# Output projection, layer norm and routing scores of the second layer, rewritten

## The edit

The weights of the projection are loaded in the phase two ahead, into space that is no longer read, and the tokens' routing vectors as columns. At the start of the phase VectorE multiplies weights and bias by the gate; the bias enters through a further matmul with a row of ones. The dot products are made by TensorE from a transposed `h`. Both inverse roots are powers with exponent -0.5 on GpSimd. The loops are written out, and VectorE runs the last step of a chunk inside the next one.

```diff
@@ phase_qkv, sync engine @@
+                late_wo, late_bo, late_tok = S["route_w"]
+                sp.dma_start(late_wo, blocks(ins["wo"])).then_inc(S["route_in"], 16)
+                sp.dma_start(late_bo, ins["bo"].partition_broadcast(P)).then_inc(S["route_in"], 16)
+                for n, name in enumerate(("q_tok", "kv_tok")):
+                    for k in range(KD):
+                        sp.dma_start(late_tok[:, k, n:n + 1],
+                                     ins[name][k * P:(k + 1) * P].rearrange("(p a) -> p a", a=1)).then_inc(S["route_in"], 16)
@@ phase_route_scores @@
-        norm = Norm(r)
...
+        Wg = r.sb("Wg", [P, B, KD, D])
+        bg = r.sb("bg", [P, B, D])
+        ones = r.sb("ones", [1, P])
+        a = r.sb("a", [P, 2, CT, D])
+        aT = r.sb("aT", [P, KD, CH])
+        h = r.sb("h", [P, 2, CT, D])
+        hT = r.sb("hT", [P, KD, CH])
...
-                sp.dma_start(Wo[:], ins["wo"].rearrange("(k p) n -> p k n", p=P)).then_inc(loads, 16)
-                sp.dma_start(bo[:], ins["bo"].partition_broadcast(P)).then_inc(loads, 16)
-                for n, name in enumerate(("q_tok", "kv_tok")):
-                    sp.dma_start(tok[:, n], ins[name].partition_broadcast(P)).then_inc(loads, 16)
...
+                gather(0)
+                gather(1)
...
+                for k in range(NK):
+                    pool.wait_ge(mean_ready, k + 1)
+                    pool.tensor_scalar(rs[:], mv[:, :, 1], EPS, None, ALU.add)
+                    pool.drain()
+                    pool.tensor_tensor(rs[:], rs[:], power[:], ALU.pow).then_inc(root_ready, 1)
...
+                    if k + 2 < NK:
+                        gather(k + 2)
...
+                    pool.wait_ge(ss_ready, k + 1)
+                    pool.tensor_scalar(rn[:], ss[:, k % 2], 1e-24, None, ALU.max)
+                    pool.drain()
+                    pool.tensor_tensor(rn[:], rn[:], power[:], ALU.pow).then_inc(size_ready, 1)
...
+                def turned_back(k):
+                    act.wait_ge(turned_h, k + 1)
+                    if k:
+                        act.wait_ge(dots_done, k)
+                    for q in range(KD):
+                        last = act.activation(hT[:, q], pH[:, q], ACT.Copy)
+                    last.then_inc(hT_ready, 1)
+
+                turned(0)
+                for k in range(NK):
+                    if k + 1 < NK:
+                        turned(k + 1)
+                    squares(k)
+                    turned_back(k)
...
-                                mm = pe.matmul(pA[:, j], aT[:, s, k, j * P:(j + 1) * P], Wo[:, k],
-                                               start=(k == 0), stop=(k == KD - 1))
-                        mm.then_inc(a_done, 1)
...
+                    for j in range(CT):
+                        for q in range(KD):
+                            pe.matmul(pA[:, j], aT[:, q, j * P:(j + 1) * P], Wg[:, s, q], start=(q == 0), stop=False)
+                        mm = pe.matmul(pA[:, j], ones[:], bg[0:1, s], start=False, stop=True)
+                    mm.then_inc(a_done, 1)
+
+                def dots(k):
+                    pe.wait_ge(h_ready, k + 1)
+                    if k:
+                        pe.wait_ge(hT_ready, k)
+                    transposes(pe, pH, h[:, k % 2], ident[:]).then_inc(turned_h, 1)
+                    pe.wait_ge(hT_ready, k + 1)
+                    if k:
+                        pe.wait_ge(dots_read, k)
+                    for j in range(CT):
+                        for q in range(KD):
+                            mm = pe.matmul(pD[:, j], hT[:, q, j * P:(j + 1) * P], tok[:, q], start=(q == 0), stop=(q == KD - 1))
+                    mm.then_inc(dots_done, 1)
+
+                pe.wait_ge(S["route_in"], 16 * 6)
+                turn(0)
+                pe.wait_ge(scaled, 1)
+                project(0)
+                for k in range(NK):
+                    if k + 1 < NK:
+                        turn(k + 1)
+                        project(k + 1)
+                    dots(k)
...
-                        for n in range(2):
-                            for j in range(CT):
-                                last = dve.tensor_tensor_reduce(junk[:, n, j], h[:, s, j], tok[:, n], 1.0, 0.0, ALU.mult,
-                                                                ALU.add, dots[:, s, n, j:j + 1])
-                        dve.drain()
-                        dve.tensor_copy(sc[:].rearrange("p (n s) t -> p s n t", n=2)[:, s, :, bass.ds(i * CT, CT)], dots[:, s])
-                    if following:
-                        i, s = following
-                        dve.wait_ge(a_done, 1)
-                        dve.sem_inc(a_done, -1)
-                        dve.tensor_tensor(h[:, s], pA[:], row4(bo[:]), ALU.add).then_inc(a_read, 1)
-                        dve.drain()
-                        c.link(dve.tensor_tensor(h[:, s], h[:, s], row4(rows[:, 1, s, GATE * D:(GATE + 1) * D]), ALU.mult))
-                        xc = x[:, bass.ds(i * CT + s * TT, CT)]
-                        c.link(dve.tensor_tensor(xc, xc, h[:, s], ALU.add))
-                        norm.stats_at(dve, c, s, x, i * CT + s * TT)
...
-                        c.link(dve.tensor_scalar(ss[:, s], ss[:, s], 1e-12, None, ALU.max))
-                        c.link(dve.reciprocal(ss[:, s], ss[:, s]))
...
+                    c.link(dve.tensor_tensor(x[:, at:at + CT], x[:, at:at + CT], pA[:], ALU.add))
+                    dve.sem_inc(a_read, 1)
...
+                    dve.wait_ge(dots_done, k + 1)
+                    dve.tensor_copy(sc[:].rearrange("p (n s) t -> p s n t", n=2)[:, s, :, i * CT:i * CT + CT],
+                                    pD[:].rearrange("p t n -> p n t")).then_inc(dots_read, 1)
...
+                for s in range(B):
+                    gate = rows[:, 1, s, GATE * D:(GATE + 1) * D]
+                    dve.tensor_tensor(Wg[:, s], Wo, row4(gate, KD), ALU.mult)
+                    dve.tensor_tensor(bg[:, s], bo, gate, ALU.mult)
+                dve.drain().then_inc(scaled, 1)
+                for k in range(NK + 1):
+                    if k < NK:
+                        residual(k)
+                        centred(k)
+                    if k >= 1:
+                        normal(k - 1)
+                    if k < NK:
+                        modulated(k)
```

More of the change, by code:

```diff
@@ L1556, in phase_route_scores @@
     nc, ins = kit.nc, kit.ins
-    x, rows, ident, A, xn, sc = S["x0"], S["rows"], S["ident"], S["V"], S["xn"], S["s4"]
+    x, A, rows, ident, sc, xn = S["x0"], S["V"], S["rows"], S["ident"], S["s4"], S["xn"]
+    Wo, bo, tok = S["route_w"]
     with Room(nc, "rts") as r:
[L1559 to L1568, removed]
-        norm = Norm(r)
+        Wg = r.sb("Wg", [P, B, KD, D])
[5 more added lines that the diff above has]
+        hT = r.sb("hT", [P, KD, CH])
+        junk = r.sb("junk", [P, CT, D])
+        ss = r.sb("ss", [P, 2, CT])
+        st = r.sb("st", [P, CT, 6])
+        mv = r.sb("mv", [P, CT, 2])
+        rs = r.sb("rs", [P, CT])
+        rn = r.sb("rn", [P, CT])
+        power = r.sb("power", [P, CT])
@@ L1570, in phase_route_scores @@
         pT = r.ps("pT", [P, KD, CH])
         pA = r.ps("pA", [P, CT, D])
[L1572 to L1575, removed]
+        pH = r.ps("pH", [P, KD, CH])
+        pD = r.ps("pD", [P, CT, 2])
@@ new lines, in phase_route_scores @@
+        scaled, steps = r.sem("scaled"), r.sem("steps")
+        a_ready, turned_a, aT_ready, a_done, a_read = (r.sem("a_ready"), r.sem("turned_a"), r.sem("aT_ready"), r.sem("a_done"),
+                                                       r.sem("a_read"))
+        mean_ready, root_ready, h_ready, ss_ready, size_ready = (r.sem("mean_ready"), r.sem("root_ready"), r.sem("h_ready"),
+                                                                 r.sem("ss_ready"), r.sem("size_ready"))
+        turned_h, hT_ready, dots_done, dots_read, xn_done = (r.sem("turned_h"), r.sem("hT_ready"), r.sem("dots_done"),
+                                                             r.sem("dots_read"), r.sem("xn_done"))
@@ L1576, in phase_route_scores, with chunk @@
+        def chunk(k):
+            return k // B, k % B
         with nc.Block() as block:
@@ L1586, in _ @@
             def _(pool):
-                def step(now, following, before):
-                    if following:
-                        i, s = following
[L1591 to L1596, removed]
@@ L1598, in _, with gather @@
-                sweep(pool, step)
+                def gather(k):
+                    i, s = chunk(k)
+                    if k >= 2:
+                        pool.wait_ge(turned_a, k - 1)
+                    for m in range(KD):
+                        last = pool.tensor_copy(a[:, k % 2, :, m * P:(m + 1) * P], A[:, 2 * s + m, i * CT:i * CT + CT])
+                    last.then_inc(a_ready, 1)
+                gather(0)
+                gather(1)
+                pool.memset(power[:], -0.5)
+                pool.drain()
```

(99 more changed lines are left out.)

## The computation

```python
# second layer: B = 2 sequences, T = 2048 tokens, D = 256; att is the attention's output
x = x + gate * (att @ wo + bo)
h = (x - mean) / sqrt(var + 1e-5) * scale + shift          # over the 256 channels
s_q, s_kv = h @ q_routing_token, h @ kv_routing_token      # one number a token each
xn = h / max(norm(h), 1e-12) * 16                          # input of both attentions that follow
# then 50 steps of coordinate descent on the scores, top-k, a local and a routed attention
```

## Where the time went without the edit

| what | value |
|---|---|
| median of 3 runs | 2875.17 us |
| profiled execution, its own time | 2878.16 us |
| its span in the trace | 2876.4 us |
| busy share of the span: TensorE, VectorE, ScalarE, GpSimd | 81%, 64%, 47%, 7% |
| stretch 2062 to 2095 us: TensorE and VectorE busy, granted clock | 14.84 and 28.33 of 33 us, 0.79 |
| stretch 2095 to 2128 us | 14.06 and 28.19 of 33 us, 0.69 |
| stretch 2210 to 2300 us (the next phase) | 70.16 and 35.78 of 90 us, 0.89 |
| last instruction that writes the tile `h` of the phase, start | 2185.5 us |

### Its profile

One profiled execution on the slowest core, in us unless ns is written; L12 is line 12 of the kernel. 1 busy time (PEld: TensorE's weight loads), 2 busy tenths in 40 slices (PEclk: granted clock), 3 DMA queues, 4 the chain that ended last, 5 costly groups with the idle time before them and its releaser, 6 DMA issues. The chain is left out here.

```text
span 2876.4 us, 47882 instructions
## 1 busy us (share of the span) xinstructions
PE 2320.7 (81%) x14351; PEld 1260.2 (44%) x14351; DVE 1838.8 (64%) x4007; ACT 1356.1 (47%) x2976; POOL 190.7 (7%) x339
## 2 busy tenths in 40 slices
PE   5669999857898856999999999999544888787568
PEld 2335565544556421334334444343332555554335
DVE  4788886532222447788788878886384444699933
ACT  2345555423331530666666666667422455544334
POOL 0011110000000000000000000000000000022220
PEclk7889999988999975999999999999877889988779
DMA  3000000010000132111110110100100000000010
GB/s 114 12 22 15 15 8 15 8 37 15 0 0 0 66 113 69 34 35 27 33 35 24 27 36 23 35 2 2 39 0 30 8 9 8 8 12 12 16 37 8
DMA packets 82157, 72.71 MB, mean 25 GB/s; under 512 B 21398, under 2 KB 79311, under 8 KB 81910
## 3 DMA queue, kind: packets, MB, share of 16 engines
q1 hardware_dynamic: 74998, 65.80, 7.7%
q0 software_dynamic: 3648, 2.15, 0.4%
q10 hardware_dynamic: 3264, 1.77, 0.2%
HBM read 50.05 MB, written 25.79 MB: 26 GB/s over the span
## 5 line engine op out<-in xcount | busy, mean ns | idle before, releaser
L1388 DVE TENSOR_REDUCE att_mx<-att_MX 128x1 f32<-128x512 f32 (+3 forms) x1280 | 704.9, 604 | 143.6 <-DVEq L1386 114.6
L1375 ACT ACTIVATE att_Pr<-att_ST 128x512 f32<-128x512 f32 (+3 forms) x1280 | 581.3, 541 | 299.4 <-ACTq L1374 278.5
L1257 PE MATMUL att_MX<-att_K,att_Q 48*128 48x512 bf16 (+3 forms) x1280 | 346.1, 362 | 78.1 <-PEq L1256 67.8
L1281 PE MATMUL att_ST<-att_Q,att_K 51*128 51x512 bf16 (+7 forms) x2560 | 339.6, 349 | 9.1 <-PEq L1279 7.7
L1301 PE MATMUL att_OV<-att_Pr,att_Vg 128*32 128x512 f32 (+3 forms) x2560 | 303.0, 545 | 0.1
L1257 PEld LDWEIGHTS att_MX<-att_K,att_Q 48*128 48x128 bf16 x1280 | 99.6, 94 | 392.4 <-issue 373.4
L1281 PEld LDWEIGHTS att_ST<-att_Q,att_K 51*128 51x128 bf16 (+1 forms) x2560 | 140.4, 94 | 92.8 <-issue 45.5
L500 PE MATMUL mix_pF<-mix_xm,cmw_Wfk 128*128 128x512 f32 x256 | 121.3, 626 | 19.7 <-DVE mix_xm L735 10.2
L926 PE MATMUL ffn_pF<-ffn_fT,ffn_w1T 128*128 128x512 f32 x256 | 117.7, 617 | 17.8 <-PEq L924 17.8
L965 DVE TENSOR_TENSOR ffn_o<-ffn_pO,ffn_b 128x256 f32<-128x256 f32 x32 | 13.6, 425 | 164.9 <-DVEq L964 164.9
L518 PE MATMUL mix_pO<-cmw_Wfv,mix_kf 128*128 128x256 f32 x512 | 112.1, 380 | 2.5 <-ACT mix_sg L571 2.5
(11 more groups left out here) (312 smaller groups left out, 3764.7 us busy)
## 6 DMA issues: line engine op xcount, KB each, us to landing
qk_pieces<-qkv_piece SPq DMA_DIRECT2D x48, 256.0 KB, 2.6
att_Q<-qk_pieces SPq DMA_DIRECT2D x384, 32.0 KB, 1.8
att_K<-qk_pieces SPq DMA_DIRECT2D x336, 32.0 KB, 1.8
mix_xin<-in_x SPq DMA_DIRECT2D x8, 512.0 KB
mix_xres<-in_x SPq DMA_DIRECT2D x8, 512.0 KB, 3.7
out<-x SPq DMA_DIRECT2D x8, 512.0 KB, 3.0
mod_wmod<-in_L_wmod SPq DMA_DIRECT2D x2, 1536.0 KB, 10.3
ffw_w<-in_w SPq DMA_DIRECT2D x2, 1024.0 KB, 7.1
```

Of the source, the lines that this page charges most:

```text
L1257: mm = pe.matmul(MX[:, (u[0] + half) % 3, 0:cols], Q[k, 0, mxg[1], c, p, rr * P:(rr + 1) * P], K[k, 0, mxg[1], w, p, 0:cols], start=True, ...
L1281: mm = pe.matmul(ST[:, 2 * p + half, r0:], K[k, part, eg[1], n // CT, p, n % CT * P:(n % CT + 1) * P], Q[k, part, eg[1], c, p, r0:], start ...
L1375: act.activation(Pr[:, e % 2, 2 * half + p, r0:], ST[:, 2 * p + half, r0:], ACT.Exp).then_inc(p_ready, 1)
L1388: return dve.tensor_reduce(mx[:, c % 2, half, p, rr, w:w + 1], MX[:, (u[0] - 1) % 3, 0:cols], AX.X, ALU.max)
```

## Measured

Change in run time: +1.3%.

| | kernel before | kernel after |
|---|---|---|
| median | 2876.78 us (4 runs, 2872.33 to 2880.04) | 2912.76 us (4 runs, 2911.61 to 2915.52) |
| ratio, 95% interval | 1 | 1.0128 [1.011, 1.0145] |
| span of the profiled execution | 2876.4 us | 2911.9 us |
| first residual of the phase to the first step of the next phase | 2062.9 to 2192.4 us | 2065.3 to 2231.9 us |
| mean distance of two chunks (7 distances) | (2173.5 - 2062.9) / 7 = 15.8 us | (2214.9 - 2065.3) / 7 = 21.4 us |

The change makes the kernel 36 us slower. Seven distances of 21.4 - 15.8 = 5.6 us are 39 us, so all of it lies inside this phase. The two phases that follow take no longer than before: from the first step after the changed phase to the end of the span it is 684.0 us before and 680.0 us after.

What follows compares the result with a forecast made beforehand. TensorE was to replace VectorE as the bound, at 13.4 us a chunk: 17 us saved over seven periods, plus 7.8 us of opening wait, minus 2.5 us for the first projection, gives 22 us and 2853 us, 8 in 10 between 2839 and 2865.

Steps and rivals of the forecast that it cites:

- The step that failed: TensorE in the changed phase: busy over three quarters of the time, granted clock near 0.9, projection 6 us a chunk.
- 13.4 forecast: Period of one chunk in the changed phase, set by TensorE: 13.4 us, 2.4 us less than before.
- The 6 us: Time expected for one chunk's projection on TensorE, 24 instructions at a granted clock near 0.9.
- VectorE, which set the period before, no longer did: VectorE in the phase: some 9.3 us a chunk left after the change, so it no longer sets the period.
- TensorE's work, one line with two trips over ScalarE a chunk: TensorE sets the chunk period, its transposes, projection and scores running in one line with two ScalarE copies.
- Both trips: ScalarE copies of the transposed input and transposed h, 1.1 us each a chunk, with 0.4 us of semaphores a chunk.
- The next phase started when this one ended: End of the changed phase: the next phase starts there, so the whole 22 us gain is kept.
- The score matmuls: 16 short TensorE instructions a chunk for the scores, estimated at 2.6 us together.
- each set of transposes: TensorE transposes of the input and of h, 1.1 us a chunk for each set.
- a gain of 5 us: Phase opening: the 7.75 us wait for weights goes, the larger first projection gives 2.5 us back.
- The rival that was named: Clock stays at its lower level: instructions 0.44 us, scores 4 us, chunk 19.5 us, kernel 2896 us; slower given 0.04.
- The chance given to a slower kernel: Whole kernel: slower 0.04, against 0.92 for faster by over 0.2% and 0.04 for within.

## Afterwards

### Why the prediction was wrong

**What was forecast and what came.** The forecast was 2853 us, 22 us faster; the kernel takes 2912.8 us, 36 us slower (ratio 1.0128 [1.011, 1.0145]).

**The main cause.** The bias was moved into the projection as a matmul with one row of ones, two one-row instructions behind every four full ones of 128 rows. In that pattern TensorE's granted clock stayed at 0.50, its lower level of 1.2 GHz, through the whole phase, though it was busy for 88% of it (159 of 180 us). Before, busy for 39% (50.6 of 130 us), the clock rose from 0.50 to 1.00 (2.4 GHz) inside the projections. With the bias added by VectorE and nothing else undone the kernel took 2844.4 us, 68 us less. With the bias matmul kept, but given 128 rows, it took 2857.2 us and the clock rose again. The 68 us can be laid out by differences of medians, in this order: 48 us for one-row columns in place of 128-row ones, nearly all of it the clock, since the columns are equally many (2912.8 to 2864.8 us, the 128-row bias with three of the four changes to one row and back in a chunk put back by one-row matmuls of 2 columns); about 8 us for those changes (to 2857.2 us; the intervals of the two ratios just overlap); 13 us for the eight further instructions a chunk, net of the VectorE pass that replaces them (to 2844.4 us).

**The step that failed** was "With TensorE now busy for over three quarters of the time I expect a granted clock near 0.9 and 6 us for the projection". The busy share came true and the clock did not follow. The granted clock was 0.50 and the projection took 12.6 us: 24 instructions at 0.43 us are 10.3 us, and four groups lose 0.59 us each at the changes between 128 rows and one, 2.4 us. The sign of the result hangs on this step. With a bias matmul of 128 rows, where the clock does rise, the chunks came 14.1 us apart (13.4 forecast) and the kernel took 2857.2 us, inside the forecast range of 2839 to 2865. The 6 us did not hold even there: seven of the eight projections began at the lower level and took 6.8 to 8.0 us.

**Steps that held.** VectorE, which set the period before, no longer did; it waited 102.8 us for the projection. TensorE's work, one line with two trips over ScalarE a chunk, did set it. Both trips cost what was said, 1.09 us of copy and 1.18 us without a matmul. The next phase started when this one ended, and what this one lost was kept but for 4 us (684.0 and 680.0 us from there to the end).

**Terms that were missized by the clock.** The score matmuls took 3.4 us instead of 2.6 and each set of transposes 1.95 us instead of 1.1; at the risen clock they take 1.8 to 1.95 and 1.04 us, so the 2.6 us fit neither level. The forecast gave the opening a gain of 5 us. It did lose its wait for weights of 7.75 us, but the first projection took 12.6 us instead of 5.8, and the first residual came as late after the start of the phase as before (18.6 us).

**The rival that was named** had the clock at the lower level and gave 2896 us. It had the mechanism but left out the changes between 128 rows and one, 2.4 us, and kept both sets of transposes at 1.1 us, so its chunk was 19.5 us instead of 22.3. The chance given to a slower kernel, 0.04, was far too low. The trace of the kernel before showed why care was needed: each of its eight projections began at 0.50 and saw the clock rise only 3.3 to 5.9 us after its start, so the rise had to be earned each time, and the new pattern of instructions stood in no row.

**Whether the rest of the change helps.** Without the bias matmul it does: 2844.4 us is 30 us below the kernel before (ratio 0.9893 [0.9873, 0.9912]). With the dot products and the bias both on VectorE the ratio is 0.9908 [0.9889, 0.9927], about the same, so the gain is that of the early weights, the gate in the weights, the powers and the stagger together, which were not told apart. With the dot products on VectorE and the one-row bias left the kernel took 2878.9 us, the clock at 0.50 still. So the dot products on TensorE cost 34 us while the clock is low (2912.8 against 2878.9 us) and nothing that these runs can tell where it rises (2844.4 against 2849.0 us). With them back on VectorE the kernel takes about as long as before the change even at the low clock.

**What stays open.** The two kernels with a 128-row bias show that the pauses at the changes do not hold the clock down, and that it rises once the one-row columns are 128-row ones. Not shown is what it is about the one-row columns: that they work one row, or that they leave stretches of full instructions of only 2.0 us, against 2.9 us in the 128-row form with the pauses. Full stretches of 2.0 us with nothing but a pause between them, and heights between 1 and 128 rows, were not tried.

The Trainium skill, page "TensorE: Matmul & The Clock Gate", Part 1, says that the throttled state is the default and that activity releases it. This trace agrees as far as the rise inside each projection goes, and adds that 12.6 us of unbroken instructions with one-row pairs among them did not release it. The page "TensorEngine Tiling (Array Packing)" of the Trainium skill, Key Properties, says that a change of the tiling mode drains the engine. The trace fits that, if going from 128 rows to one is such a change, which no run shows by itself: a group of six instructions took 3.15 us with one-row pairs and 2.56 us without, both at clock 0.50.

### What to carry to other kernels

A bias as a matmul with a row of ones is not free: it costs its full columns (1024 one-row columns took 3.7 us at the lower clock), a pause at each change between 128 rows and one (about 0.3 us at that clock), and it can cost the clock of everything around it. If it must be on TensorE, give it all 128 rows (1/128 against a broadcast bias, 2857.2 us here) or put it in one block ahead of the dense run (2866.1 us); if VectorE has time to spare, add it there (2844.4 us). When a forecast needs TensorE at its upper clock, look at which instructions ran where the clock rose, not at the busy share.

### What the runs showed of the hardware

- TensorE can be 88% busy for 180 us and never be granted more than the lower clock: every 10 us window from 2050 to 2240 us read 0.50 with one-row matmuls interleaved, while the same count of instructions at 128 rows read 0.51 to 0.97 between 2050 and 2160 us.
- One-row work at the head of a projection, 3.7 us of it, left the clock free to rise in the 16 full instructions behind it (5.0 to 6.5 us against 6.9 us at the lower level).
- A pair of changes between 128 rows and one row costs about 0.6 us at the lower clock (3.15 against 2.56 us a group).
- The lower clock makes the short instructions slow as well: 16 score instructions of 2 columns took 3.58 us at 0.50 and 1.95 us at 1.00.
- A power on GpSimd took 1.04 us for 128 x 4 elements; at two a chunk it was waited for only behind the last chunk.
